# Another order for the 18 projection, norm, rotation and output events of a tile in the local-attention layers

## The diff under test

For a tile whose events fall in two per piece (width of at most 256 columns) and that has four outputs of an earlier tile beside it, the order of the 18 events becomes a fixed string, `WAVE`; other tiles keep the order of `stream`. The pieces go k0, k1, q0, q1 in place of k0, q0, k1, q1. The share of the window that an event gets now counts, beside its matmuls, a pause by kind (in all tiles). The offsets that sort the queues of ScalarE and VectorE are other numbers: for VectorE the projection's copy moves ahead by 0.38, values and outputs go back by 0.13, the scaling of a rotation goes back by 0.4 behind its norm, the mask "K" by 1.0. No instruction is added or taken away.

```diff
@@ -1056,6 +1056,8 @@
 
 
 LLAG = 3
+WAVE = "TRRNTRNVOTORNOOTNV"
+PAUSE = {"R": 0.23, "N": 3.47, "T": 1.38, "V": 1.51, "O": 0.49}
 HALO_BLOCKS = [(-4, 2), (-2, 2)]
 
 
@@ -1156,6 +1158,8 @@
 
         b0, nb = self.blocks(p)
         n = 4 // self.per_bank(p)
+        if p > 0 and n == 2 and len(outs) == 4:
+            return self.wave(p, outs, rest)
         pieces = [(kq, j) for j in range(n) for kq in (("k",) if p < 0 else ("k", "q"))]
         fill = [("V", p, b0 + i) for i in range(nb)] + outs
         out = []
@@ -1171,6 +1175,17 @@
             out.append(("N", p) + u)
             rest = ("T", p) + u
         return out + fill, rest
+
+    def wave(self, p, outs, rest):
+
+        b0, nb = self.blocks(p)
+        pieces = [("k", 0), ("k", 1), ("q", 0), ("q", 1)]
+        due = {kind: [(kind, p) + u for u in pieces] for kind in "RN"}
+        due["T"] = [rest] + [("T", p) + u for u in pieces]
+        due["V"] = [("V", p, b0 + i) for i in range(nb)]
+        due["O"] = list(outs)
+        out = [due[kind].pop(0) for kind in WAVE]
+        return out, due["T"][0]
 
     def place(self):
         rest = None
@@ -1195,7 +1210,7 @@
             first = 0.0
             if t + 1 == self.NLQ:
                 first = 0.45
-            total = sum(self.matmuls(ev) * self.cost(ev) for ev in evs)
+            total = sum(self.matmuls(ev) * self.cost(ev) + PAUSE[ev[0]] for ev in evs)
             at = 0.0
             for ev in evs:
                 for j in range(self.matmuls(ev)):
@@ -1204,6 +1219,7 @@
                         share = max(share, first)
                     self.slots[n0 + int(share * (n1 - n0))][1].append((ev, j))
                     at += self.cost(ev)
+                at += PAUSE[ev[0]]
         for n, (t, hp, g) in enumerate(self.units):
             self.slots[n][0].append((t, hp, g))
             self.slots[n + LLAG][2].append((t, hp, g))
@@ -1234,17 +1250,18 @@
             self.last_unit[(t, hp)] = n
 
     def scalar_order(self):
-        out = [(self.end[("S",) + u] + 0.3, ("S",) + u) for u in self.units]
-        out += [(self.end[ev] + 0.3, ev) for ev in self.aux if ev[0] == "N"]
-        out += [(self.end[("A",) + self.units[n]] + 0.3, ("D",) + th)
+        out = [(self.end[("S",) + u] + 0.5, ("S",) + u) for u in self.units]
+        out += [(self.end[ev] + 0.63, ev) for ev in self.aux if ev[0] == "N"]
+        out += [(self.end[("A",) + self.units[n]] + 0.24, ("D",) + th)
                 for th, n in self.last_unit.items()]
         return [ev for at, ev in sorted(out, key=lambda e: e[0])]
 
     def vector_order(self):
-        out = [(self.end[ev] + 0.3, ev) for ev in self.aux if ev[0] in "RVO"]
-        out += [(max(self.end[ev] + 0.3, self.end[("N",) + ev[1:]] + 1.9), ev)
+        out = [(self.end[ev] - 0.08, ev) for ev in self.aux if ev[0] == "R"]
+        out += [(self.end[ev] + 0.43, ev) for ev in self.aux if ev[0] in "VO"]
+        out += [(max(self.end[ev] + 0.3, self.end[("N",) + ev[1:]] + 2.3), ev)
                 for ev in self.aux if ev[0] == "T"]
-        out += [(self.end[("S",) + u] + 1.5, ("K",) + u) for u in self.units
+        out += [(self.end[("S",) + u] + 2.5, ("K",) + u) for u in self.units
                 if group_masks(self.R, self.l, u[0], u[2])]
         out += [(self.end[("A",) + self.units[n]] + 2.2, ("M",) + th)
                 for th, n in self.last_unit.items()]
```

## The computation

```python
def _layer(x, wqkv, qs, ksc, wo, lg, lb, w1, b1, w2, b2):
    h = shift_token(x)
    q, k, v = jnp.split(h @ wqkv, 3, axis=-1)       # 8 heads of 64
    q = l2norm(to_heads(q)) * qs
    k = l2norm(to_heads(k)) * ksc
    q, k = rotary_xpos(q, k)
    o = local_attention(q, k, v)                    # softmax over at most 513 keys
    x = x + o @ wo
    ...                                             # layernorm, gated feed-forward
```

## Where the time went without the edit

| what | value |
|---|---|
| time, median of 3 runs | 3024.04 us (3021.76 to 3055.83) |
| the profiled execution's own time | 3023.37 us |
| its span on the slowest core (core 4) | 3021.5 us |
| spans of the cores 0, 2, 4, 6 | 3018.6, 3020.6, 3021.5, 3012.9 us |
| spans of the cores 1, 3, 5, 7 | 2901.3, 2905.5, 2898.1, 2907.7 us |
| busy over the span: TensorE, VectorE, ScalarE, GpSimd | 85%, 46%, 41%, 14% |
| mean granted TensorE clock, core 4 | 0.943 |

### One profiled run, no edit

The page is one execution under the profiler, slowest core; times in us unless marked ns, Lnnn a source line. Parts: engine busy times, 40 slices in busy tenths (PEclk is TensorE's granted clock), DMA queues, the critical chain, the costliest instruction groups (busy, mean ns, idle before and its releaser), DMA issues. The chain is left out here.

```text
span 3021.5 us, 47703 instructions; the slowest of 8 cores (2898.1 to 3021.5 us)
## 1 busy us (share of the span) xinstructions
PE 2572.4 (85%) x15442; PEld 1328.0 (44%) x15442; DVE 1382.4 (46%) x2681; ACT 1245.1 (41%) x1903; POOL 416.8 (14%) x518
## 2 busy tenths in 40 slices
PE   6899898898733688868999999978886799999996
PEld 2443333335411455534555555445553355555542
DVE  1432322222047566547634443355664673444367
ACT  1546665786722466654211111136664421111133
POOL 3000000000014000025200110110000531111022
PEclk9999999999966999988999999999997899999998
DMA  9212122202055100013012221010000505622002
GB/s 139 60 61 71 36 62 54 59 12 64 10 139 179 55 12 8 8 28 58 2 31 32 43 36 30 14 25 8 11 10 1 84 1 98 106 43 36 1 35 106
DMA packets 105635, 140.88 MB, mean 47 GB/s; under 512 B 8190, under 2 KB 83376, under 8 KB 105268
## 3 DMA queue, kind: packets, MB, share of 16 engines
q0 software_dynamic: 53744, 69.25, 14.2%
q1 hardware_dynamic: 45412, 58.04, 6.3%
q10 hardware_dynamic: 6240, 10.49, 1.1%
HBM read 164.85 MB, written 34.40 MB: 66 GB/s over the span
## 5 line engine op out<-in xcount | busy, mean ns | idle before, releaser
L1974 ACT ACTIVATE EF_gl<-psAll,pvc 128x427 bf16<-128x427 f32 (+1 forms) x264 | 163.2, 618 | 931.0 <-PE psAll L1919 930.8
L820 ACT ACTIVATE EA_ex<-psAll 128x1024 bf16<-128x1024 f32 (+4 forms) x600 | 447.7, 767 | 197.5 <-PE psAll L743 89.7
L2059 DVE SCALAR_TENSOR_TENSOR EF_h<-psAll,pvc,EF_gl 128x427 bf16<-128x427 f32 (+1 forms) x264 | 175.0, 663 | 597.2 <-ACT EF_gl L1974 576.1
L1538 ACT ACTIVATE EL_ex<-psAll,bias_l 128x1024 bf16<-128x1024 f32 (+3 forms) x240 | 208.2, 893 | 138.5 <-PE psAll L1472 138.3
L2045 DVE TENSOR_TENSOR EX<-EX,psAll 128x427 f32<-128x427 f32 x480 | 262.6, 591 | 3.9 <-PE psAll L1897 3.7
L1916 PE MATMUL psAll<-EXB,EWA 128*128 128x427 bf16 x1056 | 215.7, 348 | 35.4 <-POOL EXB L1815 35.4
L1428 PE MATMUL psAll<-EXB,EWA 128*128 128x256 bf16 (+1 forms) x1280 | 178.2, 282 | 66.0 <-DVE EL_V L1617 23.9
L1897 PE MATMUL psAll<-EF_h,EF_WB 128*128 128x427 bf16 (+1 forms) x1056 | 228.9, 346 | 0.5 <-DVE EF_h L2059 0.5
L1919 PE MATMUL psAll<-EXB,EWA 128*128 128x427 bf16 x1056 | 216.5, 348 | 0.0
L1897 PE MATMUL psAll<-EF_h,EWA 128*128 128x427 bf16 x1056 | 214.7, 345 | 0.0
L1916 PE MATMUL psAll<-EXB,EF_WB 128*128 128x427 bf16 (+1 forms) x1056 | 213.2, 345 | 0.0
(11 more groups left out here) (161 smaller groups left out, 3624.4 us busy)
## 6 DMA issues: line engine op xcount, KB each, us to landing
EWA<-w POOLq DMA_DIRECT2D x54, 256.0 KB, 8.2
EL_r<-rspill SPq DMA_DIRECT2D x24, 427.0 KB, 5.3
x0spill<-EX ACTq DMA_DIRECT2D x6, 1708.0 KB, 19.4
EX<-x0spill POOLq DMA_DIRECT2D x6, 1708.0 KB, 12.9
y<-EX SPq DMA_DIRECT2D x12, 854.0 KB, 4.2
EF_WB<-w POOLq DMA_DIRECT2D x36, 256.0 KB, 15.6
EA_xr<-xk SPq DMA_DIRECT2D x24, 256.0 KB, 3.4
EA_rd<-denspill SPq DMA_DIRECT2D x48, 128.0 KB, 2.9
```

Source lines behind the costliest of these rows:

```text
L820: a.activation(out=ex[n % NEX][:, :, lo:w], in_=B.ps[:, 2 * (n % 2):2 * (n % 2) + 2, lo:w], func=AF.Exp, scale=0.125).then_inc(exp_d, 1)
L1538: a.activation(out=ex[n % NEX][:, :, 0:w], in_=B.ps[:, 2 * (n % 2):2 * (n % 2) + 2, 0:w], func=AF.Exp, scale=8.0, bias=B.bias[:]).then_inc ...
L1974: a.activation(out=gl[n % 2][0:cw, 0:w], in_=B.bank(2 + n % 2)[0:cw, 0:w], func=AF.Gelu, bias=B.pcol(l, PV_B1G, c0 // 128)[0:cw, :]).then_ ...
L2059: v.scalar_tensor_tensor(out=h2[i % 2][0:cw, k, 0:w], in0=B.bank(n % 2)[0:cw, 0:w], scalar=B.pcol(l, PV_B1A, c0 // 128)[0:cw, :], in1=gl[n ...
```

## Timing with the edit

Change in run time: -3.6%.

The kernel after runs at 0.9643 of the time before (95% interval 0.9576 to 0.9711). Its profiled execution has a span of 2916.2 us on its slowest core, core 0, and the same core of the kernel before had 3018.6 us, so 102.4 us went. Traces are compared on core 0 from here on, unless another core is named. (The medians can't be set side by side: several runs had one die at a lower TensorE clock; the ratio leaves these out.)

The account below looks back on a forecast made before the run. TensorE was taken to bound the local layers by its gaps: 4.8 us of waits per window, about 2 left, so 14 x 2.8 = 39 us gained, giving 2985 us, 8 times in 10 between 2960 and 3018.

Parts of the forecast that it names:

- TensorE bounds the local layers: Local-attention layers, middle tile projected while the one before attends: TensorE busy 33.72 of 40 us, its gaps the cost.
- the waits for the copies of projections and value blocks: First local layer: output and value products wait 14.0 and 13.7 us, projections 9.6; 37.3 of 240 us.
- the number of events between two that share a bank: Tiles 2 to 8: only a four-matmul rotation separates projection and bank user; new order removes most of 27.7 us share.
- the whole gain, 39 us: Tiles 2 to 8 of both local layers: 14 windows at 2.8 us each, credited to the new order.
- the attention behind a norm: Tiles 2 to 8: a norm with attention behind it, or a whole projection, separates a projection from its bank's user.
- The waits that were to stay: In the 14 windows: about 2 us per window left to new pairs and value to projection, an estimate.
- new pairs of events: In the 14 windows: output to output with a rotation between, output to norm, norm to norm; within about 2 us left.
- 4.8 us of waits per window: Local layers: a tile of about 31 us holds 37.3 x 31 / 240 = 4.8 us of the three waits.
- The windows that were to stay as they are: Local layers: the window's other tiles, first and last, stay unchanged, as do work and traffic.
- The way to the other side: VectorE and ScalarE queues delay what TensorE needs: 7 us waits per window, 3055 us; slower by over 2% had chance 0.04.

## Looking back

### Why the prediction was too small

**The main cause.** The kernel became 3.6% faster because TensorE's idle time in the local layers nearly vanished. In a stretch of the first local layer that takes in the whole windows of its third to eighth tile, it fell from 35.1 to 5.6 us, for nearly the same matmuls, and the stretch from 212.6 to 176.0 us. It took all three parts of the change at once: the new order of the 18 events of a tile, the pauses that spread these events between the attention products, and the offsets that set the queue orders of VectorE and ScalarE. The new order alone ran at 0.994 of before, the pauses alone at 1.006, the offsets alone at 0.993, order with offsets at 1.005, pauses with offsets at 0.984, order with pauses at about 0.977 (one time, no interval), all at 0.964. Added up, the three alone would give 0.8%, not 3.6%. Each part removes a different wait, and each bares one that another part removes:

- The pauses put attention products between an event and the next that needs its bank. That helps only if VectorE and ScalarE use the time. In the old queue order VectorE's next instruction there was the softmax division, which waited for ScalarE's reciprocal, with the copy that frees TensorE's bank behind it; the copy started 1.64 us after the projection (0.48 before), and with the pauses alone the kernel lost 0.6%.
- The offsets put the copy ahead of the division (no division stands right ahead of the copy in 21 of 27 places of the kernel after, and in 2 of 27 before). With the pauses alone and that one swap made, the kernel went from 1.006 to 0.985 of before, some 63 us, and TensorE's waits for the copy in the stretch fell from 38.1 to 0.6 us. This is shown by the one swap. The offsets alone left the copy behind the division and gained 0.7% in another way: ScalarE made the reciprocal ahead of the norm, and the copy started 0.17 us after the projection; this is read from the traces and was not tested by itself.
- The order takes apart the pairs that are then left: with pauses and offsets but the old order, the second of two outputs waited for a rotation's scaling and a rotation for its norm, and 27.8 us of idle time stayed in the stretch; with the order it is 5.6, and the time goes from 0.984 to 0.964.

The Trainium skill says in "PSUM — Partial Sum Buffer", section "Engine vs sequencer instructions", that the queues of ScalarE, VectorE and GpSimd are strictly first in, first out. The traces agree: with the pauses alone 25 finished projections waited behind a division for 1.81 us each on average, while VectorE stood idle ahead of it.

**Which engine sets the pace, and where.** The prediction said that TensorE bounds the local layers, by its gaps and not by its work alone, and named the waits for the copies of projections and value blocks. That was right: they were 32.5 of its 35.1 us of idle time in the stretch, and they fell to 4.3.

**What the new order does by itself.** The prediction took the number of events between two that share a bank as the cause of the waits and credited the new order with the whole gain, 39 us. This step was wrong. The new order alone gained 0.6%, some 18 us; on top of the other two parts it was worth 1.9 points (0.984 to 0.964). The prediction did name the attention behind a norm, but gave it no term. A swap that moved the rotation behind the value or output events, made in the kernel before, gained only 0.4%: the wait moved to the norm behind the value block, 12.6 us in the stretch. The number of events between is one part of it; the others are the time that lies between them, and what stands ahead in the other engine's queue.

**The waits that were to stay.** The prediction left about 2 us of waits per window to new pairs of events, and so 2.8 us of gain in each of the 14 windows (seven in each of the two local layers) where the new order acts. Measured, a whole window of the third to the eighth tile went from 32.4 to 26.7 us with 0.6 us of idle time left in it, and the 14 windows gave 81.3 us against the predicted 39, 5.8 each. This term was mis-sized by half, and the prediction had no term for the pauses and the offsets; without the pauses, order and offsets together were even slower than before.

**What a wait costs.** The prediction counted 4.8 us of waits per window, which it took as 31 us long, as all that could be gained. A window was 32.4 us long. The idle time of a whole window was 5.2 us, and 5.7 us were gained, of which idle time is 4.6. The rest is a cost that no wait shows: a matmul of 256 columns has a record of 0.27 us, and matmuls that follow each other begin 0.11 us apart, so each gap costs about 0.16 us beside the idle time. In the stretch the gaps, short ones too, went from 67 (core 4) to 24, which by an estimate from these numbers is 6.9 us, and TensorE's busy time there went down by 7.0 us (177.4 to 170.4).

**The windows that were to stay as they are.** The prediction put nothing for the first window and the last two of a layer, since the new order leaves them alone. They gave 25.1 us of the 106.4 that the two layers gave. The pauses and the offsets act on them too: with pauses and offsets but the old order everywhere the first tile's window took 22.6 us (27.2 before, 23.1 after), the ninth's 37.5 (41.3 and 37.9) and the tenth's scores 24.1 (28.3 and 23.1), in the first layer. A part of that is the clock: in the first layer the mean granted clock of the first window was 0.86 before and 0.94 after, that of the tenth 0.71 and 0.93, and how much of their 18.0 us (both layers) it is was not separated. In the ninth, which gave 7.1 us, the clock was 1.00 in both.

**The way to the other side.** The prediction's danger, a queue order that puts an operation ahead of one that TensorE needs sooner, is real and is what made the pauses alone slower (1.006): there the division stood ahead of the copy. In the change as made no division stands right ahead of the copy in 21 of 27 places, and the copy starts 0.19 us after the projection.

### What to carry to other kernels

When several engines work through fixed orders, spacing on one of them and the queue order on the others are one design: move work apart on the engine that bounds, and look at once what stands ahead of the freeing copy in the other queue; an instruction that waits for a third engine should stand behind the copy that frees a bank. Test such parts together as well as alone, because here each of the three was worth under 1% by itself, and the pauses alone and the pair of order and offsets were losses. In a sum, take all tiles that a changed constant reaches, not only those with the changed order, and add to each wait what its gap costs beside the idle time, 0.16 us here.

### What the runs showed of the hardware

The granted clock of TensorE was 1.00 in the middle stretch of before, where TensorE was busy for 83% of the time (177.38 of 212.50 us), and of after, where it was busy for 97%. But the same share of busy time came with different clocks. In the tenth tile's scores of the first layer, before and after, TensorE was busy for 67% and 68% of the time, at a mean granted clock of 0.71 and 0.93:

```profile
1297.00:1325.20 28.20, 18.79 (x141) 9.82 (x142) 10.25 (x34) 17.48 (x29) 1.91 (x3) 0.71 0.00 1
1257.80:1280.80 23.00, 15.74 (x143) 8.98 (x144) 10.01 (x32) 17.18 (x29) 1.86 (x3) 0.93 0.00 1
```

The kernel with order and offsets had short pieces at 0.5 (1.2 GHz) even in its middle stretch, as from 1242 to 1244 us, for a mean of 0.97, at the 83% of busy time (182.53 of 221.1 us) that the kernel before had at 1.00. So the share of busy time alone does not tell which level is granted, and what does was not tested.
